# A graph-attention and mixture-of-experts kernel: every second low part of the scaled values made on GpSimd in place of VectorE

## The chip, the cores and the metric

One NeuronCore of a Trainium2 chip. The metric is the device time of one execution in microseconds; times of several executions are given by their median. Engines are named TensorE (PE in the profile), VectorE (DVE), ScalarE (ACT), GpSimd (POOL) and SyncE (SP, which here only issues DMAs).

## The reference

Two layers over 4096 tokens of 256 features. Each is a graph attention with a residual and a mixture of experts with a residual:

```python
x = x + gnn0(layernorm(x), adj)     # 4 heads of 64
x = x + moe0(layernorm(x))          # 8 experts, top 2, hidden 1024
x = x + gnn1(layernorm(x), adj)     # 8 heads of 32
x = x + moe1(layernorm(x))          # 8 experts, top 2, hidden 512

# a gnn: h = x @ W, for every head
e = leaky_relu(e_src[:, None] + e_dst[None, :], 0.2)
alpha = softmax(where(adj, e, -inf), over the neighbours)
out = alpha @ h                     # elu behind it in gnn0
```

Since exp(leaky_relu(s + d)) is one of two products of a factor of the row and a factor of the neighbour, the kernel needs only a 0/1 matrix (is s + d positive) and, for every head, the values h scaled with either factor. Those scaled values are f32 and go to TensorE as two f16 numbers: the high part is the value rounded to f16, the low part is the value less the high part.

## The kernel before, in words

The program is a row of blocks, one function each, and all engines meet at a barrier behind every block: `constants`; then for each layer `project` (tag L0p, L1p), the attention (L0a, L1a), `residual_gate` (L0g, L1g) and `experts` (L0e, L1e). Inside a block each engine runs its own list in the order written, and semaphores tie them together. No scheduler or planner decides anything.

`project` normalises the tokens, multiplies them with the weights, takes a maximum over all partitions on GpSimd (line 242) and scales. The change lies in its last part, a loop over NU = 2H units n: head h = n // 2 and factor g = n % 2, so 8 units of 128x2080 elements in layer 0 and 16 of 128x1056 in layer 1. "Step n" in the prediction is unit n. Three operations make a unit:

- `rise(n)` on VectorE: a small copy (line 465) and the multiply (line 466) into the f32 buffer TM[n % 2]; from n = 2 on it waits for `hi_done`, the high part of step n - 2, which reads the same buffer.
- the high part on ScalarE: TM cast into UV (line 370), `hi_done`.
- `low(n)` on VectorE: TM less the high part, into UV (line 473).

VectorE's order is rise(0), then for each n: rise(n), move, low(n - 1); and move, low(NU - 1) behind the loop.

`move` exists in layer 0 alone. There the block also turns the adjacency matrix: strips are loaded by SyncE (line 231), transposed on TensorE in halves (line 255), shifted from PSUM to the buffer blk by VectorE (even halves, line 418) and ScalarE (odd halves, line 335), and stored to `mask_t` in groups of 4 strips from ScalarE's queue (line 325). Two steps of the last part are one group. blk holds two groups, and a group's first move waits for the store of two groups before:

```python
if g >= 2:
    dve.wait_ge(m_stored[g % 2], 16 * (g // 2))
```

GpSimd in `project` clears a small tile and takes the maximum, nothing else. Its next arithmetic is at line 916 in `residual_gate` of layer 0, a subtraction of 1 from each of 8 groups of 128x1024, which VectorE's line 1007 waits for:

```python
for g in range(NG):
    pool.wait_ge(x_loaded[g], 16)
    nc.gpsimd.tensor_scalar(four(Y, g), four(Y, g), -1.0, None, ALU.add).then_inc(lowered, 1)
```

[...]

Of the kernel before, what the change touches and what calls it, by code (L numbers as in the profile page):

```python
# [8 lines left out]
ALU = mybir.AluOpType  # L9
# [43 lines left out]
def spaces(nc, ctx, tag):  # L53
    def sb(name, shape, dt):
        return ctx.enter_context(nc.sbuf_tensor(f"{tag}_{name}", shape, dt))

    def ps(name, shape, dt):
        return ctx.enter_context(nc.psum_tensor(f"{tag}_{name}", shape, dt))

    held = []  # L60

    def sem(name):
        held.append(nc.alloc_semaphore(f"{tag}_{name}"))
        return held[-1]

    def clear():
        if held:
            nc.clear_and_free_semaphores(held)
            nc.all_engine_barrier()  # L69

    ctx.callback(clear)
    return sb, ps, sem
# [66 lines left out]
def project(nc, tag, H, D, xv, w_rows, w_cols, a_src, a_dst, bias, ident, s_rows, UV, NEGD, BIGD, AL, BE, HB, mask=None, diagonal=None):  # L139
# [5 lines left out]
    NU = 2 * H  # L145
# [3 lines left out]
    with ExitStack() as ctx:  # L149
        sb, ps, sem = spaces(nc, ctx, tag)  # L150
# [20 lines left out]
        TM = sb("TM", [P, 2, NT, D1], F32)  # L171
# [4 lines left out]
        x_loaded = [sem(f"x_loaded{g}") for g in range(8)]  # L176
        stats, std, scaled, normed, turned, xt_ready, projected, h_out, dve_chain = (sem(n) for n in
            ("stats", "std", "scaled", "normed", "turned", "xt_ready", "projected", "h_out", "dve_chain"))
        s_ready, s_turned, s_out, s_stored, maxes, all_max, args, exps, risen, hi_done = (sem(n) for n in
            ("s_ready", "s_turned", "s_out", "s_stored", "maxes", "all_max", "args", "exps", "risen", "hi_done"))  # L180
        if mask is not None:
            adj, mask_t, ident16 = mask
            adj_v = adj.rearrange("(s q) j -> s q j", q=P)
# [54 lines left out]
        @block.gpsimd  # L238
        def _(pool):
            nc.gpsimd.memset(AB[:], 0.0).then_inc(zeroed, 1)  # L240
            pool.wait_ge(maxes, 1)
            nc.gpsimd.partition_all_reduce(MA[:], MX[:], P, bass.bass_isa.ReduceOp.max).then_inc(all_max, 1)

        @block.tensor
        def _(pe):
# [132 lines left out]
        def _(dve):  # L378
# [31 lines left out]
            def move(step):  # L410
                for m in halves(step):
                    if m % 2 == 0:
                        s = m // 2
                        g, a = divmod(s, A)
                        dve.wait_ge(flipped, m + 1)
                        if g >= 2:
                            dve.wait_ge(m_stored[g % 2], 16 * (g // 2))
                        nc.vector.tensor_scalar(blk[:, g % 2, 0:HALF, 2 * P * a:2 * P * (a + 1)].bitcast(U32), pm[:, 0].bitcast(U32),
                                                MASK_SHIFT, None, ALU.logical_shift_left).then_inc(moved_dve, 1)
# [40 lines left out]
            def rise(n):  # L460
                h, g = divmod(n, 2)
                if n >= 2:
                    dve.wait_ge(hi_done, n - 1)
                e = EX[:, g, :, h:h + 1]
                nc.vector.tensor_copy(TM[:, n % 2, :, D:D1], e)
                nc.vector.tensor_tensor(TM[:, n % 2, :, 0:D], HB[:, :, h * D:(h + 1) * D], e.broadcast_to([P, NT, D]),
                                        ALU.mult).then_inc(risen, 1)

            def low(n):
                h, g = divmod(n, 2)  # L470
                dve.wait_ge(hi_done, n + 1)
                dve.wait_ge(risen, n + 1)
                ch.link(nc.vector.tensor_tensor(UV[:, h, :, 2 * g + 1, :], TM[:, n % 2], UV[:, h, :, 2 * g, :], ALU.subtract))

            rise(0)
            for n in range(1, NU):
                rise(n)
                move(T + n - 1)
                low(n - 1)
            move(T + NU - 1)  # L480
            low(NU - 1)


def attention(nc, tally, tag, H, D, IB, s_rows, mask_t, UV, NEGD, BIGD, AL, BE, OUT):
# [823 lines left out]
def program(nc, x, adj, L0_gnn_W, L0_gnn_a_src, L0_gnn_a_dst, L0_ffn_Wg, L0_ffn_bg, L0_ffn_W1, L0_ffn_b1, L0_ffn_W2, L0_ffn_b2,  # L1308
# [13 lines left out]
    with ExitStack() as top:  # L1322
# [20 lines left out]
        for n, L in enumerate(layers):  # L1343
            tag, H, D = f"L{n}", L["H"], L["D"]
            with ExitStack() as layer:
                sbl, _, _ = spaces(nc, layer, tag)
                OUT = sbl("OUT", [P, NT, DM], F32)
                with ExitStack() as att:
                    sba, _, _ = spaces(nc, att, tag)
                    UV = sba("UV", [P, H, NT, 4, D + 1], F16)  # L1350
                    NEGD, BIGD, AL, BE = (sba(v, [P, NT, H], F32) for v in ("NEGD", "BIGD", "AL", "BE"))
                    s_rows = nc.dram_tensor(f"{tag}_s_rows", [T * H, 2 * P], F32).ap()
                    project(nc, tag + "p", H, D, L["x"], L["w_rows"], L["w_cols"], *L["a"], L["bias"], ident, s_rows, UV, NEGD, BIGD, AL, BE, OUT,
                            mask=(adj, mask_t, ident16) if n == 0 else None, diagonal=(mask_t, eye) if n == 1 else None)
                    attend = attention_split if n == 0 else attention
                    attend(nc, tally, tag + "a", H, D, L["IB"], s_rows, mask_t, UV, NEGD, BIGD, AL, BE, OUT)
                residual_gate(nc, tag + "g", L["x"], OUT, L["elu"], L["gamma"], L["beta"], L["wg"], L["bg"], ident, falls, tri, ones, firsts,
                              slots, turns, places, counters, own, spare, fresh, IDX, TEX, AFTER, xn_rows, y_rows[n])
            experts(nc, tally, tag + "e", L["HH"], L["w1"], L["b1"], L["w2"], L["b2"], L["gamma"], L["beta"], ident, IDX, TEX, AFTER, xn_rows, y_rows[n])
# [21 lines left out]
```

## Time and profile before

| | us |
|---|---|
| three runs | 2779.1, 2780.59, 2787.43 (median 2780.59) |
| the profiled execution | 2775.76 |
| its span, first to last instruction | 2773.5 |
| VectorE busy in the span | 1935.7 (70%) |
| GpSimd busy | 411.8 (15%) |
| ScalarE busy | 1449.1 (52%) |
| TensorE busy | 2299.5 (83%) |

All positions in the text are microseconds from the start of the span of the profiled execution, whose own time is 2.3 us above its span and 4.8 us under the median of the runs. A timeline row gives the start, the length, the engine, the line, the operation and what it writes and reads; in brackets stands how long the engine was idle ahead of it and who released it. Rows of the same line that follow each other are merged (x2, x8). An instruction's length can overlap the next one's start by about a tenth of a microsecond on VectorE and ScalarE.

### The profile page before, as it was taken

The numbers are of one execution on the slowest core, as the hardware profiler recorded it, in microseconds if no ns is written. First come the engines' busy times: TensorE is split into PE (matmuls) and PEld (weight loads), VectorE is DVE, ScalarE is ACT, GpSimd is POOL, SyncE is SP. The second block draws the span as 40 slices with busy tenths as digits, with TensorE's granted clock in tenths as the row PEclk, the third lists the DMA queues.
The fourth block names the chain that finished last, engine by engine and source line by source line (L and its number), as shares of the span: only waits on it lengthen the run. The fifth ranks groups of instructions, "written<-read, shape, count | busy, mean of one in ns | idle before, by whom it ended". The sixth has DMA issues, their size and how long they took to land. (4 is left out here: it accounts for less than half of the span.)

```text
span 2773.5 us, 87958 instructions
## 1 busy us (share of the span) xinstructions
PE 2299.5 (83%) x35590; PEld 2192.7 (79%) x35590; DVE 1935.7 (70%) x3131; ACT 1449.1 (52%) x1699; POOL 411.8 (15%) x325
## 2 busy tenths in 40 slices
PE   5659999999449999999561997987997996678887
PEld 4559999999439999999541997987997995567776
DVE  4868898989654444444276998997998997644444
ACT  4668787877412222221144876876876885222232
POOL 1000000000312333333100000000000000056664
PEclk9869999999559999999785999998999997589999
DMA  5751211110428222222302112123112103263333
GB/s 203 253 189 22 78 35 62 49 48 11 160 82 248 36 40 37 39 40 34 93 20 91 26 26 79 26 25 79 26 26 79 26 11 109 77 191 60 62 61 45
DMA packets 150346, 201.37 MB, mean 73 GB/s; under 512 B 22801, under 2 KB 108209, under 8 KB 149681
## 3 DMA queue, kind: packets, MB, share of 16 engines
q1 hardware_dynamic: 105776, 140.42, 17.3%
q0 software_dynamic: 27648, 38.36, 8.6%
q10 hardware_dynamic: 16512, 16.78, 1.7%
q8 instruction: 301, 4.93, 0.7%
q14 instruction: 109, 0.88, 0.1%
HBM read 140.79 MB, written 54.73 MB: 70 GB/s over the span
## 5 line engine op out<-in xcount | busy, mean ns | idle before, releaser
L641 PE MATMUL L1a_po<-L_UV,L1a_M 128*128 128x132 f16 x8192 | 735.4, 223 | 128.4 <-DVE L1a_M L583 113.1
L641 PEld LDWEIGHTS L1a_po<-L_UV,L1a_M 128*128 128x128 fp8e4 x8192 | 729.0, 99 | 115.5 <-issue 114.1
L643 PEld LDWEIGHTS L1a_po<-L_UV,L1a_MB 128*128 128x128 fp8e4 x8192 | 726.0, 99 | 29.7 <-issue 29.7
L643 PE MATMUL L1a_po<-L_UV,L1a_MB 128*128 128x66 f16 x8192 | 735.7, 194 | 12.3 <-issue 12.3
L554 ACT ACTIVATE L1a_SS<-L1a_SB,L_BIGD 128x1024 fp8e4<-128x1024 f32 x512 | 572.2, 1153 | 143.1 <-DVE L1a_M L583 132.3
L807 PE MATMUL L0a_po<-L_UV,L0a_M 128*128 128x130 f16 x4096 | 508.2, 220 | 37.9 <-DVE L0a_M L742 31.8
L810 PEld LDWEIGHTS L0a_po<-L_UV,L0a_M 128*128 128x128 fp8e4 x8192 | 507.4, 98 | 3.5 <-issue 3.5
L810 PE MATMUL L0a_po<-L_UV,L0a_M 128*128 128x65 f16 x8192 | 508.3, 195 | 0.2 <-issue 0.2
L708 ACT ACTIVATE L0a_SS<-L0a_SB,L_BIGD 128x1024 fp8e4<-128x1024 f32 x384 | 412.9, 1143 | 95.4 <-DVE L0a_M L742 95.4
L807 PEld LDWEIGHTS L0a_po<-L_UV,L0a_M 128*128 128x128 fp8e4 x4096 | 405.7, 99 | 36.0 <-issue 36.0
L573 DVE TENSOR_SCALAR L1a_SS<-L1a_SB,L_NEGD 128x1024 uint8<-128x1024 f32 x512 | 381.7, 746 | 34.8 <-issue 18.4
L583 DVE TENSOR_TENSOR L1a_M<-L1a_SS,L1a_MB 128x512 uint32<-128x512 uint32 x512 | 349.5, 683 | 37.6 <-PE L1a_po L643 22.0
L1251 ACT ACTIVATE L0e_GT<-L0e_HB 128x512 f32<-128x512 f32 x144 | 90.8, 630 | 411.5 <-DVE L0e_HB L1280 411.5
L1206 PEld LDWEIGHTS L0e_p<-L0e_XT,L0e_WS 128*128 128x128 f32 x2304 | 270.0, 193 | 6.4 <-issue 2.3
L1206 PE MATMUL L0e_p<-L0e_XT,L0e_WS 128*128 128x128 f32 x2304 | 270.6, 276 | 2.4 <-DVE L0e_WS L1270 2.4
L1217 PE MATMUL L0e_py<-L0e_W,L0e_GT 128*128 x1152 | 260.4, 379 | 0.0
L1217 PEld LDWEIGHTS L0e_py<-L0e_W,L0e_GT 128*128 128x128 f32 x1152 | 213.3, 190 | 26.1
L1165 POOL DMA_INDIRECT L1e_XS<-xn_rows,all_IDX x72 | 79.8, 1108 | 1008.3 <-POOLq L69 986.7
L1280 DVE TENSOR_TENSOR L0e_HB<-L0e_p,L0e_B 128x512 f32<-128x512 f32 x144 | 99.6, 691 | 146.1 <-PE L0e_p L1206 144.3
L740 DVE TENSOR_TENSOR L0a_M<-L0a_SS,L0a_MB 128x1024 uint32<-128x1024 uint32 x128 | 156.6, 1224 | 51.4 <-PE L0a_po L810 45.2
L1206 PEld LDWEIGHTS L1e_p<-L1e_XT,L1e_WS 128*128 128x128 f32 x1152 | 136.1, 194 | 62.1 <-DVE L1e_WS L1270 58.7
L1206 PE MATMUL L1e_p<-L1e_XT,L1e_WS 128*128 128x128 f32 x1152 | 147.7, 282 | 35.9 <-issue 30.6
(314 smaller groups left out, 2607.4 us busy)
## 6 DMA issues: line engine op xcount, KB each, us to landing
L0p_rows<-in_adj SPq DMA_DIRECT2D x32, 512.0 KB, 5.1
mask_t<-L0p_blk ACTq DMA_DIRECT2D x8, 2048.0 KB, 11.1
L0a_MB<-mask_t SPq DMA_DIRECT2D x16, 1024.0 KB, 6.1
L0e_W<-in_L_ffn_W SPq DMA_DIRECT2D x16, 1024.0 KB
L1a_SB<-L_s_rows SPq DMA_DIRECT2D x32, 512.0 KB, 8.5
L1a_MB<-mask_t SPq DMA_DIRECT2D x16, 1024.0 KB, 5.1
L0a_SB<-L_s_rows SPq DMA_DIRECT2D x16, 512.0 KB, 5.9
L1e_W<-in_L_ffn_W SPq DMA_DIRECT2D x16, 512.0 KB
```

What stands on the lines that cost most here:

```text
L554: nc.scalar.activation(SS[:, u % NS, :].bitcast(F8).rearrange("p (i b) -> p b i", b=2)[:, 0, :], SB[:, h % NSB, :], ACT.Sigmoid, bias=BIGD ...
L573: nc.vector.tensor_scalar(SS[:, u % NS, :].rearrange("p (i b) -> p b i", b=2)[:, 1, :], SB[:, h % NSB, :], NEGD[:, 2 * t + 1, h:h + 1], fl ...
L583: nc.vector.tensor_tensor(M1[:, u % NM, :].bitcast(U32), SS[:, u % NS, :].bitcast(U32), MB[:, t, :].bitcast(U32), ALU.bitwise_and).then_in ...
L641: nc.tensor.matmul(o[:, 0:2 * W], m1[:, u % NM, q, bi, bj], uv, start=j == 0 and at == 0, stop=j == NT - 1, skip_group_check=True)
L643: last = nc.tensor.matmul(o[:, 2 * W:3 * W], mb[:, t, q, bi, bj], uv[:, W:2 * W], start=False, stop=j == NT - 1, skip_group_check=True)
L708: last = nc.scalar.activation(SS[:, q % NS, tt, :].bitcast(F8).rearrange("p (i b) -> p b i", b=2)[:, b, :], SB[:, h % NSB, :], ACT.Sigmoid ...
L740: nc.vector.tensor_tensor(M1[:, q % NM].bitcast(U32), SS[:, q % NS].bitcast(U32), mb, ALU.bitwise_and).then_inc(cut, 1)
L807: nc.tensor.matmul(sums[:, h % 2, a, bi, 0:2, :], m1[:, q % NM, tt, a, bi, bj], u, start=j == 0 and bi == 0, stop=j == NT - 1, skip_group_ ...
L810: last = nc.tensor.matmul(sums[:, h % 2, a, bi, 2, :], m0[:, q % NM, tt, a, bi, bj], v[:, part, :], start=False, stop=j == NT - 1 and part ...
L1206: last = nc.tensor.matmul(p1[:, (s * HV + v) % 2, q, :], WS[:, s % 2, c, h:h + P], XT[:, s % 2, c, :], start=c == 0, stop=c == KC - 1)
L1217: last = nc.tensor.matmul(py[:, s % 2, 0:DM], GT[:, s % 2, h, :], w, start=h == 0, stop=h == HT - 1)
L1280: nc.vector.tensor_tensor(HB[:, (s * HV + v) % 2], p1[:, (s * HV + v) % 2], bias, ALU.add).then_inc(biased, 1)
```

## The change

GpSimd makes low(n) for every odd n, in both projections; VectorE keeps the even ones. GpSimd waits for the high part (which is itself behind the multiply) and raises a new semaphore `low_done`. VectorE's rise(n) of an odd n from 3 on, which overwrites the buffer that low(n - 2) reads, waits for it.

```diff
@@ gpsimd
             pool.wait_ge(maxes, 1)
             nc.gpsimd.partition_all_reduce(MA[:], MX[:], P, bass.bass_isa.ReduceOp.max).then_inc(all_max, 1)
+            for n in range(1, NU, 2):
+                pool.wait_ge(hi_done, n + 1)
+                nc.gpsimd.tensor_tensor(UV[:, n // 2, :, 3, :], TM[:, 1], UV[:, n // 2, :, 2, :], ALU.subtract).then_inc(low_done, 1)
@@ vector, rise(n)
                 if n >= 2:
                     dve.wait_ge(hi_done, n - 1)
+                    if n % 2:
+                        dve.wait_ge(low_done, n // 2)
@@ vector
             for n in range(1, NU):
                 rise(n)
                 move(T + n - 1)
-                low(n - 1)
+                if n % 2:
+                    low(n - 1)
             move(T + NU - 1)
-            low(NU - 1)
```

The order of instructions on VectorE in layer 1's projection, steps 1 to 4, as it was (COPY and TENSOR_TENSOR into TM are rise, TENSOR_TENSOR into UV is low; semaphore numbers are reused, so the waits carry layer 0's names):

```order
L465 COPY L1p_TM<-L1p_EX 128x32
L466 TENSOR_TENSOR L1p_TM<-L_OUT,L1p_EX 128x32x32
L473 TENSOR_TENSOR L_UV<-L1p_TM,L_UV 128x32x33 [waits L0p_risen,L0p_hi_done]
L465 COPY L1p_TM<-L1p_EX 128x32 [waits L0p_hi_done,L0p_dve_chain]
L466 TENSOR_TENSOR L1p_TM<-L_OUT,L1p_EX 128x32x32
L473 TENSOR_TENSOR L_UV<-L1p_TM,L_UV 128x32x33 [waits L0p_risen,L0p_hi_done]
L465 COPY L1p_TM<-L1p_EX 128x32 [waits L0p_hi_done,L0p_dve_chain]
L466 TENSOR_TENSOR L1p_TM<-L_OUT,L1p_EX 128x32x32
L473 TENSOR_TENSOR L_UV<-L1p_TM,L_UV 128x32x33 [waits L0p_risen,L0p_hi_done]
L465 COPY L1p_TM<-L1p_EX 128x32 [waits L0p_hi_done,L0p_dve_chain]
```

and as it is with the change (its lines stand 5 higher):

```order
L470 COPY L1p_TM<-L1p_EX 128x32
L471 TENSOR_TENSOR L1p_TM<-L_OUT,L1p_EX 128x32x32
L478 TENSOR_TENSOR L_UV<-L1p_TM,L_UV 128x32x33 [waits L0p_risen,L0p_hi_done]
L470 COPY L1p_TM<-L1p_EX 128x32 [waits L0p_hi_done,L0p_dve_chain]
L471 TENSOR_TENSOR L1p_TM<-L_OUT,L1p_EX 128x32x32
L470 COPY L1p_TM<-L1p_EX 128x32 [waits L0p_low_done,L0p_hi_done]
L471 TENSOR_TENSOR L1p_TM<-L_OUT,L1p_EX 128x32x32
L478 TENSOR_TENSOR L_UV<-L1p_TM,L_UV 128x32x33 [waits L0p_risen,L0p_hi_done]
L470 COPY L1p_TM<-L1p_EX 128x32 [waits L0p_hi_done,L0p_dve_chain]
L471 TENSOR_TENSOR L1p_TM<-L_OUT,L1p_EX 128x32x32
```

The low part of step 1 has gone from between the rises of steps 2 and 3, and rise 3 has a wait on `low_done` in its place.

GpSimd's order from the projection to the residual stage of layer 0, what was taken out and what was put in (ISA is a configuration instruction; the one of line 242 with operands is the maximum):

```order
 L242 ISA
 L242 ISA L0p_MA<-L0p_MX 128x5
+L245 ISA
+L245 TENSOR_TENSOR L_UV<-L0p_TM,L_UV 128x32x65 x4
 L149 UNCONDITIONAL_BRANCH
 L68 ISA x2
-L911 UNCONDITIONAL_BRANCH
-L916 ISA
-L916 TENSOR_SCALAR L0g_Y<-L0g_Y 128x1024 x8
-L827 UNCONDITIONAL_BRANCH
+L916 UNCONDITIONAL_BRANCH
+L921 TENSOR_SCALAR L0g_Y<-L0g_Y 128x1024 x8
```

The configuration instruction that stood at the start of the residual stage now stands behind the maximum in the projection. In layer 1 there is one more: before, GpSimd went from the maximum to the experts' indirect DMAs with none in between, and now one stands ahead of its 8 subtractions.

## Rows read from the trace of the kernel before

**Rows 1.** Busy time of each engine in the block of the second projection

```profile
1363.00:1489.70 126.70, 47.64 (x206) 35.59 (x206) 87.11 (x207) 51.87 (x93) 0.55 (x2) 0.70 0.18 54
```

**Rows 2.** Timeline of VectorE, last part of layer 1's projection

```profile
1454.20 1.22 DVE L466 TENSOR_TENSOR L1p_TM<-L_OUT,L1p_EX 128x1024 f32<-128x1024 f32 x1
1455.34 1.25 DVE L473 TENSOR_TENSOR L_UV<-L1p_TM,L_UV 128x1056 f16<-128x1056 f32 x1
...
1456.73 1.22 DVE L466 TENSOR_TENSOR L1p_TM<-L_OUT,L1p_EX 128x1024 f32<-128x1024 f32 x1
...
1459.25 1.22 DVE L466 TENSOR_TENSOR L1p_TM<-L_OUT,L1p_EX 128x1024 f32<-128x1024 f32 x1
...
1485.62 2.58 DVE L473 TENSOR_TENSOR L_UV<-L1p_TM,L_UV 128x1056 f16<-128x1056 f32 x2
```

**Rows 3.** Timeline of ScalarE there

```profile
1455.45 1.12 ACT L370 CAST L_UV<-L1p_TM 128x1056 f16<-128x1056 f32 x1 [1.42 <-DVE L1p_TM L466]
...
1485.74 1.12 ACT L370 CAST L_UV<-L1p_TM 128x1056 f16<-128x1056 f32 x1 [1.41 <-DVE L1p_TM L466]
```

**Rows 4.** Timeline of VectorE, last part of layer 0's projection

```profile
108.67 2.29 DVE L466 TENSOR_TENSOR L0p_TM<-L_OUT,L0p_EX 128x2048 f32<-128x2048 f32 x1
...
115.69 2.28 DVE L466 TENSOR_TENSOR L0p_TM<-L_OUT,L0p_EX 128x2048 f32<-128x2048 f32 x1
117.89 0.68 DVE L418 TENSOR_SCALAR L0p_blk<-L0p_pm 128x512 uint32<-128x512 uint32 x1
...
129.97 2.28 DVE L466 TENSOR_TENSOR L0p_TM<-L_OUT,L0p_EX 128x2048 f32<-128x2048 f32 x1
...
147.19 0.69 DVE L418 TENSOR_SCALAR L0p_blk<-L0p_pm 128x512 uint32<-128x512 uint32 x1 [0.65 <-DMA mask_t<-L0p_blk]
```

**Rows 5.** Timeline of ScalarE there (ACTq: its DMA issues)

```profile
107.38 1.97 ACT L370 CAST L_UV<-L0p_TM 128x2080 f16<-128x2080 f32 x1
...
117.69 1.02 ACT L335 ACTIVATE L0p_blk<-L0p_pm 128x1024 uint16<-128x1024 uint16 x1 [1.34 <-DMA mask_t<-L0p_blk]
...
156.03 0.54 ACTq L325 DMA_DIRECT2D mask_t<-L0p_blk  x1
```

**Rows 6.** Timeline of GpSimd and VectorE in layer 0's residual stage

```profile
721.79 1.23 DVE L1008 SCALAR_TENSOR_TENSOR L0g_Y<-L_OUT,L0g_Y 128x1024 f32<-128x1024 f32 x1
722.38 3.27 POOL L916 TENSOR_SCALAR L0g_Y<-L0g_Y 128x1024 f32<-128x1024 f32 x1
...
731.84 2.77 POOL L916 TENSOR_SCALAR L0g_Y<-L0g_Y 128x1024 f32<-128x1024 f32 x1
731.91 2.04 DVE L1008 SCALAR_TENSOR_TENSOR L0g_Y<-L_OUT,L0g_Y 128x1024 f32<-128x1024 f32 x1
...
742.92 1.23 DVE L1008 SCALAR_TENSOR_TENSOR L0g_Y<-L_OUT,L0g_Y 128x1024 f32<-128x1024 f32 x1
```

**Rows 7.** Timeline of GpSimd in the first block, constants

```profile
12.31 2.32 POOL L122 TENSOR_SCALAR_AFFINE_SELECT const_eye<-const_eye 128x512 f32<-128x512 f32 x1
14.70 0.61 POOL L125 CAST all_eye<-const_eye 128x512 fp8e4<-128x512 f32 x1
```

**Rows 8.** Timeline around layer 1's maximum

```profile
1443.68 0.17 DVE L445 TENSOR_REDUCE L1p_MX<-L1p_MT 128x1 f32<-128x16 f32 x1
...
1443.99 0.42 POOL L242 PARTITION_ALL_REDUCE L1p_MA<-L1p_MX  x1 [80.32 <-DVE L1p_MX L445]
```

**Rows 9.** Start of layer 0's residual stage: configuration, landing of the load of 707.66, timeline

```profile
L916 POOLq MODIFY_POOL_CONFIG  x2: 11/11/11, 707.7 to 707.8; - x2
...
DMA to landing us min/median/max: 5.2/5.2/5.2
...
716.86 2.80 POOL L916 TENSOR_SCALAR L0g_Y<-L0g_Y 128x1024 f32<-128x1024 f32 x1 [620.14 <-issue]
...
719.86 1.89 DVE L1007 SCALAR_TENSOR_TENSOR L0g_Y<-L0g_XR,L0g_Y 128x1024 f32<-128x1024 f32 x1 [12.07 <-POOL L0g_Y L916]
```

**Rows 10.** The page's DMA issues: KB each, median us to landing

```profile
mask_t<-L0p_blk ACTq DMA_DIRECT2D x8, 2048.0 KB, 11.1
```

More of the change, by code:

```diff
@@ L178, in project @@
             ("stats", "std", "scaled", "normed", "turned", "xt_ready", "projected", "h_out", "dve_chain"))
-        s_ready, s_turned, s_out, s_stored, maxes, all_max, args, exps, risen, hi_done = (sem(n) for n in
-            ("s_ready", "s_turned", "s_out", "s_stored", "maxes", "all_max", "args", "exps", "risen", "hi_done"))
+        s_ready, s_turned, s_out, s_stored, maxes, all_max, args, exps, risen, hi_done, low_done = (sem(n) for n in
+            ("s_ready", "s_turned", "s_out", "s_stored", "maxes", "all_max", "args", "exps", "risen", "hi_done", "low_done"))
         if mask is not None:
```

## The prediction

> **What bounds the kernel now.** I read first the busy times by stage. The program is a row of blocks with a barrier behind each, so a microsecond at the end of a block is one of the kernel. VectorE is busy 87.11 of the second projection's 126.70 us, GpSimd 0.55 [rows 1]. The change works in the last part of both projections, where a step n makes one scaled tile: VectorE multiplies (line 466), ScalarE rounds to the high part (line 370), VectorE subtracts for the low part (line 473).
>
> I read VectorE's timeline of that part. In layer 1 there are 16 steps and nothing else: multiply, low, multiply, low without a gap. Two steps are 1459.25 - 1454.20 = 5.05 us, and the last low part ends at 1485.62 + 2.58 = 1488.20 [rows 2]. ScalarE needs 1.12 us and waits for VectorE [rows 3]. So VectorE bounds this part alone.
>
> In layer 0 there are 8 steps, and between multiply and low part stand the mask moves (line 418). Two steps are 129.97 - 115.69 = 14.28 us [rows 4]. But ScalarE's move of a new group waits until 117.69 for the store of two groups before, and the last such wait reaches VectorE too, 0.65 us ahead of 147.19 [rows 4, 5]. VectorE's own move starts at 117.89, only 0.2 us behind that release: the stores of the mask are a second bound, 0.2 us below the first. The reader is to see that a faster VectorE wins next to nothing in layer 0, and all it saves in layer 1.
>
> **The change, part by part.** Every second low part (4 in layer 0, 8 in layer 1) leaves VectorE, and the multiply two steps on, which reuses its buffer, now waits for GpSimd. All turns on what GpSimd needs for one: P1 us for 128x1056 and P0 for 128x2080, two inputs. The trace has no such operation, and bounds it by rows. GpSimd's subtraction of a constant on 128x1024 takes 2.77 us [rows 6]; per element that is 2.85 for P1 and 5.62 for P0. The far ends are its cast, 0.61 for 512 elements (P1 1.26, P0 2.48), and its select, 2.32 for 512 (P1 4.79, P0 9.43) [rows 7].
>
> How it shares with VectorE shows in the residual stage. VectorE's addition of two tiles takes 1.23 us alone; where it came 0.07 us after GpSimd's operation it took 2.04, so it lost 0.82. Three other collisions give the same sum: VectorE is let in 0.89 us after GpSimd's start, though that runs for 2.77. The other way round, GpSimd's operation came at 722.38 into VectorE's of 721.79 and took 3.27, 0.50 more: it began at 722.88, 0.14 before VectorE's end at 723.02 [rows 6]. So the two take turns at the reading of operands, and 0.88 us is what GpSimd's reading of 1024 elements takes. Two inputs make 2 x 0.88 x 1056/1024 = 1.8 us a floor for P1 (3.6 for P0). I take the middle between this floor and the nearest row, P1 = 2.33 and P0 = 4.6, as two streams in are more than one and one subtraction is less than the two-stage scalar operation.
>
> [...]
>
> *Layer 1.* Take steps 3 to 5. The high part of step 3 ends at 1455.45 + 1.12 = 1456.57; GpSimd starts 0.14 us behind a VectorE release (1443.85 to 1443.99) [rows 3, 8], at 1456.71. VectorE's multiply of step 4 starts at 1456.73 [rows 2]: a tie. In my forecast VectorE has it, since it is dispatched from its own queue with no wait; GpSimd then begins at 1456.73 + 1.22 - 0.14 = 1457.81 and is done at 1460.14. Multiply 5 comes 0.14 later, at 1460.28, as multiply 4 does behind low 2 (1456.59 to 1456.73). The pair takes 6.08 instead of 5.05, so 7 pairs cost +7.2. At the end GpSimd starts at 1485.74 + 1.12 + 0.14 = 1487.00 [rows 3] and is done at 1489.33, 1.1 us behind the 1488.20 of before; the low part of step 14 on VectorE lies beside it. Layer 1: **+8.3 us**, or 8 x P1 - 10.3.
>
> *Layer 0.* The high part of step 1 ends at 107.38 + 1.97 = 109.35 [rows 5], inside multiply 2 (108.67 to 110.96), which is in its turn there for certain. GpSimd begins at 110.82 and is done at 115.42; multiply 3 starts at 115.56, where it was 115.69, and its move then finds the store landed at 117.69. From there multiply 4 starts half a pair (7.14) later, as before, and the next pairs would take 7.14 + 2.29 - 0.14 + 4.6 + 0.14 = 14.03 against 14.28; the stores hold them to what they were. The last low part on GpSimd ends near 158 us, and the block waits for its last mask store, issued at 156.03, where a store takes 11.1 us to land [rows 5, 10]. Layer 0: **0**, as long as P0 stays under 5.0. Above that multiply 3 is P0 - 4.73 late, each of two pairs P0 - 4.85 longer, and the 0.65 us wait ahead of 147.19 takes its part: 3 x P0 - 15.1.
>
> *Code loading.* The order shows a second effect. [...] Before, the switch back stood at line 916, at the start of the residual stage of layer 0: issued at 707.7, first subtraction at 716.86, VectorE waiting for it until 719.86 (12.07 us in all) though the first tile had landed at 707.66 + 5.2 = 712.9 [rows 9]. Now it stands in the projection, hidden. The stage starts 716.86 - 712.9 = 4.0 us earlier, and VectorE, ScalarE and TensorE follow at their old distances; ScalarE's exponentials are done for the first tile by then. Layer 0's stage: **-4.0 us**. A load takes at most the 9.1 us of line 916. In layer 0 it is issued behind the maximum, which multiplies 0 and 1 and low 0 need too, some 10 us before GpSimd's first subtraction. In layer 1 it is new: from 1444.4 [rows 8] to 1453.5 at most, where the first low part would begin at 1452.76 (5.05 before the 1457.81 of step 3). I take 0 and keep +0.7 for the range. ScalarE's and TensorE's own work is unchanged.
>
> **Sum:** +8.3 + 0 - 4.0 = +4.3 us. The profiled execution took 2775.76 us (span 2773.5), the median of the runs is 2780.59; the sum is put on the median: 2784.9 us. Some 0.3% (8.3 us) is what a measurement of this kernel can tell from no change.
>
> **The rivals.**
> (a) *GpSimd wins the tie in layer 1* (0.25). It reads from 1456.71 for 1.8 us, multiply 4 runs 1458.51 to 1459.73, multiply 5 starts at 1459.87: a pair of 5.67, +4.3 for seven, +1.1 at the end, -4.0: +1.4, 2782.0 us. For it: 0.02 us decide, and a collision 0.07 us apart went to GpSimd. Within it, VectorE could be shut out for GpSimd's whole operation (0.1 of the 0.25): multiply 4 then starts at 1459.04, the pair is 6.20, the sum 8.1 + 1.1 - 4.0 = +5.2, 2785.8 us. [...] The collisions of rows 6 speak against it: by it VectorE would have lost 2.7 us where it lost 0.82.
> (b) *GpSimd's subtraction is as slow as its scalar operation, and VectorE stands waiting for it* (0.22): the wait on the new semaphore takes the place of the work removed. P1 2.85 gives 8 x 2.85 - 10.3 = 12.5, P0 5.62 gives 1.8, less 4.0: +10.3, 2790.9 us, slower. It decides from P1 = 2.7 us up (P0 5.3: 11.3 + 0.8 - 4.0 = 8.1). For it: the 2.77 us row is the nearest one; against: it is a form with two operations. At the select's price it would be 28.0 + 13.2 - 4.0 = +37.2, 2817.8 us (0.05).
> (c) *The residual stage gives nothing* (0.08), if something that the trace does not show held its first subtraction: +8.3, 2788.9 us.
> (d) *GpSimd is quick* (0.05): at the cast's price a pair is 1457.81 + 1.26 + 0.14 - 1454.20 = 5.01, and the sum -4.2; only if the two did not collide at all would a pair lose its 1.25 us of low part, and the sum be -8.8 - 4.0 = -13. Since VectorE's three instructions in a pair and GpSimd's reading must take turns, layer 1 can hardly win.
>
> **How the numbers follow.** The forecast (VectorE wins the tie, P1 2.33) has 0.35, (a) 0.25, (b) 0.27 with the select's price, (c) 0.08, (d) 0.05. Point 2784.9. Range: from (d)'s -4.2 with a little for the scatter, 2775.5, to (b)'s 2790.9 with +0.7 for the late code and the scatter, 2794.0; outside are the select's price and a part of (d). Slower by over 0.3%: (b) and a third of (c), 0.3. Faster: (d) without collisions, 0.05. Within: 0.65.
>
> **What would show it.** GpSimd's subtraction 2.33 us on 128x1056 and 4.6 on 128x2080 beyond the time it stands behind VectorE; pairs of 6.1 us in layer 1 with VectorE idle ahead of every second copy (line 470), released by GpSimd; in layer 0 moves that still start at the stores' landings; the configuration instruction gone from the residual stage, whose first subtraction starts 5.2 us after the first load. It is wrong if the pairs of layer 1 come out under 5.05 us, if multiplies grow longer than 1.22 us (then GpSimd goes first), or if the residual stage is as long as before.

## The result, and the profile after

The changed kernel takes 2771.93 us in the median of 20 runs (2761.29 to 2782.49), the kernel before, run beside it, 2780.55 us (20 runs, 2774.74 to 2798.8). The ratio is 0.9965, 95% interval 0.9953 to 0.9978: 9.7 us less (6 to 13). A second set of runs gave 0.9966 (0.9952 to 0.9980). The forecast was 4.3 us more, 2784.9 us, in a range from 2775.5 to 2794.0; the measured time lies below the range, and a gain of over 0.3% had a chance of 0.05. A difference in microseconds behind a ratio is what the ratio is off 1, times 2780.5 us. Every ratio compares executions in the chip's usual state; a single one, of 6071.63 us in the second measurement of the version with the loading alone, was not in it and is left out.

The profiled execution after has a span of 2770.2 us, 3.3 below the one before, where the medians differ by 8.6: single executions of one kernel scatter by some 20 us. So the profiles are used below for the lengths of stages, and the ratios for the total.

**Where it lost, the second projection.** The window of its block, and the last part's own (columns: span, then busy time and count of PE, PEld, DVE, ACT and POOL; TensorE's granted clock; DMA share; GB/s):

```profile
1354.75:1486.75 132.00, 46.29 (x206) 34.34 (x206) 90.65 (x199) 51.88 (x93) 17.49 (x10) 0.69 0.17 52
...
1439.09:1485.30 46.21, 0.00 (x0) 0.00 (x0) 43.73 (x40) 17.84 (x16) 16.94 (x8) 0.50 0.00 0
```

The block was 126.70 us [rows 1]. VectorE has eight low parts less and is busy 90.65 us instead of 87.11. The timeline of a pair of steps in the last part says why:

```profile
1439.09 0.20 DVE L470 COPY L1p_TM<-L1p_EX 128x32 f32<-128x32 f32 x1
...
1442.88 0.20 DVE L470 COPY L1p_TM<-L1p_EX 128x32 f32<-128x32 f32 x1
1442.89 2.16 POOL L245 TENSOR_TENSOR L_UV<-L1p_TM,L_UV 128x1056 f16<-128x1056 f32 x1 [7.17 <-ACT L_UV L373]
1442.99 3.15 DVE L471 TENSOR_TENSOR L1p_TM<-L_OUT,L1p_EX 128x1024 f32<-128x1024 f32 x1
...
1450.67 1.21 DVE L471 TENSOR_TENSOR L1p_TM<-L_OUT,L1p_EX 128x1024 f32<-128x1024 f32 x1
...
1451.90 1.21 DVE L471 TENSOR_TENSOR L1p_TM<-L_OUT,L1p_EX 128x1024 f32<-128x1024 f32 x1
1451.92 2.35 ACT L373 CAST L_UV<-L1p_TM 128x1056 f16<-128x1056 f32 x2 [3.40 <-DVE L1p_TM L471]
1453.06 1.26 DVE L478 TENSOR_TENSOR L_UV<-L1p_TM,L_UV 128x1056 f16<-128x1056 f32 x1
1454.34 2.12 POOL L245 TENSOR_TENSOR L_UV<-L1p_TM,L_UV 128x1056 f16<-128x1056 f32 x1 [3.64 <-ACT L_UV L373]
1454.35 2.16 DVE L470 COPY L1p_TM<-L1p_EX 128x32 f32<-128x32 f32 x1
1456.42 1.21 DVE L471 TENSOR_TENSOR L1p_TM<-L_OUT,L1p_EX 128x1024 f32<-128x1024 f32 x1
...
1483.10 2.11 POOL L245 TENSOR_TENSOR L_UV<-L1p_TM,L_UV 128x1056 f16<-128x1056 f32 x1 [3.64 <-ACT L_UV L373]
```

GpSimd needs 2.11 us. It starts at 1454.34, VectorE's copy 0.01 us later, and the copy of 32 elements, 0.20 us when alone, lasts 2.16 us: VectorE stands until GpSimd is done. In the first pair the copy came first and the multiply took the loss, 3.15 us instead of 1.22, 1.93 more. No idle time stands ahead of VectorE's rows: it doesn't wait at the semaphore, it is shut out while "busy". From multiply 4 to multiply 6 the pair is 1456.42 - 1450.67 = 5.75 us instead of 5.05. Before, the first copy stood here:

```profile
1447.79 0.20 DVE L465 COPY L1p_TM<-L1p_EX 128x32 f32<-128x32 f32 x1
```

From there to the end of the last low part it was 1488.20 - 1447.79 = 40.4 us [rows 2], and is 1483.10 + 2.11 - 1439.09 = 46.1.

**Where it won.** First the residual stage of layer 0, its timeline and the landing of its first load:

```profile
703.91 4.41 SPq L898 DMA_DIRECT2D L0g_Y<-in_x  x8
...
707.56 17.60 POOL L921 TENSOR_SCALAR L0g_Y<-L0g_Y 128x1024 f32<-128x1024 f32 x6 [555.01 <-DMA L0g_Y<-in_x]
...
710.58 1.89 DVE L1012 SCALAR_TENSOR_TENSOR L0g_Y<-L0g_XR,L0g_Y 128x1024 f32<-128x1024 f32 x1 [6.53 <-POOL L0g_Y L921]
...
DMA to landing us min/median/max: 3.6/3.6/3.6
```

The configuration instruction is gone [rows 9] and the first subtraction starts as the load lands. VectorE waits 6.53 us instead of 12.07. Then, which no term of the sum had, the start of the program. GpSimd's timeline after, and the configuration instruction of line 101:

```profile
2.36 0.15 POOL L101 IOTA all_falls<- 128x8 f32 x1 [0.30 <-issue]
...
9.75 0.11 POOL L240 MEMSET L0p_AB<- 128x16 f32 x1 [1.11 <-POOLq L69]
...
L101 POOLq MODIFY_POOL_CONFIG  x2: 12/14/17, 2.3 to 2.3; - x2
```

Before, the same instruction at line 101 stood there too, and the same operation came out of it far later:

```profile
9.03 0.14 POOL L101 IOTA all_falls<- 128x8 f32 x1 [6.98 <-issue]
...
16.43 0.11 POOL L240 MEMSET L0p_AB<- 128x16 f32 x1 [1.12 <-POOLq L69]
...
L101 POOLq MODIFY_POOL_CONFIG  x2: 11/11/11, 2.1 to 2.1; - x2
```

The block of constants ends 6.7 us earlier (line 240 at 9.75, before at 16.43), with not one instruction of it changed. In the trace of before the configuration instruction stands at line 101 (2.1 us), at line 242 (16.7 us in layer 0, 1363.9 in layer 1) and at line 916 (707.7 us). In the trace after it stands at line 101 (2.3 us), at line 242 (9.8 and 1355.6 us) and at line 245, GpSimd's subtractions (93.2 and 1435.7 us).

### The profile page after: what moved, and what is told of

The parts are those of the page before. It is cut to its first block and busy times, and to the rows that moved or that the text cites. A ratio compares the mean times of both kernels' runs of the same rounds, so it can differ in the third digit from the quotient of the medians.

```text
span 2770.2 us, 87947 instructions
## 1 busy us (share of the span) xinstructions
PE 2301.4 (83%) x35590; PEld 2194.8 (79%) x35590; DVE 1933.2 (70%) x3119; ACT 1449.4 (52%) x1699; POOL 449.2 (16%) x337
```

## Theories

*Theory.* Both gains are a wait at GpSimd's switch from the maximum to its arithmetic, and which of the two ran last counts across the end of an execution. The prediction and the expectations call this wait code loading; the name is the author's assumption, as no trace shows what GpSimd does in it. Before, the maximum of layer 1 was the last of the two in an execution, and line 101 waited 6.98 us. Now subtractions stand behind that maximum, and line 101 waits 0.30 us. *Rival 1:* the gain comes from VectorE's freed low parts, and the start differs by chance. For layer 1, *theory:* GpSimd's subtraction shuts VectorE out for its whole length, as if it held a lock. *Rival 2:* VectorE waits for the semaphore.

## Experiments: code loading

First the two halves of the change. Both edits restrict it to one layer (here layer 0; for layer 1 `mask is None`):

```
+    shared = mask is not None
...
-            for n in range(1, NU, 2):
+            for n in (range(1, NU, 2) if shared else ()):
...
-                    if n % 2:
+                    if n % 2 and shared:
...
-                if n % 2:
+                if n % 2 or not shared:
                     low(n - 1)
             move(T + NU - 1)
+            if not shared:
+                low(NU - 1)
```

> GpSimd makes low parts in layer 0's projection alone; layer 1 is as before. Theory (GpSimd's loaded code outlives an execution, and moved code loading is the gain): the last code loaded is again the maximum's, so the first GpSimd operation of the program waits near 7 us as before; the residual stage of layer 0 is 5.7 us shorter, the last part of layer 0's projection about 1 us: 6.5 us faster than before, near 2774. Rival 1 (the gain comes from the low parts that VectorE no longer makes in layer 0, and the start differs by chance): the last part of the projection or the start shows it, not the residual stage, and the start can be either 2.4 or 9.0. Rival 2 (layer 1 gains): 0 to 2 us faster at most.

> GpSimd makes low parts in layer 1's projection alone; layer 0 is as before, with the configuration instruction in the residual stage. Theory: the program start is 6.7 us shorter (first GpSimd operation at 2.4 us instead of 9.0), the last part of layer 1's projection 5.8 us longer: about 1 us faster than before, 2779.7. Rival 1 (start differs by chance): the start is as before and the kernel 5.8 us slower, 2786. My forecast's price for layer 1 without the start: +8.3, 2788.9.

Layer 0 alone: ratio 0.9981 (0.9965 to 0.9998), 5.3 us less than before. Layer 1 alone: 0.9992 (0.9976 to 1.0008), 2.2 us less, where the interval holds no change but not the 5.8 us more of a start that moved by chance. The split by stage is the theory's (table below): layer 0 alone has a residual stage of 106.3 us and the late start, layer 1 alone the early start and a residual stage of 111.7 us.

Then the code loading with nothing else. All low parts are back on VectorE, and one subtraction of a single column, whose result nobody reads, stands behind the maximum (for one layer, under `if mask is None:` or its opposite):

```
             nc.gpsimd.partition_all_reduce(MA[:], MX[:], P, bass.bass_isa.ReduceOp.max).then_inc(all_max, 1)
+            pool.wait_ge(all_max, 1)
+            nc.gpsimd.tensor_tensor(SW[:], MA[:, 0:1], MA[:, 0:1], ALU.subtract).then_inc(switched, 1)
+            pool.wait_ge(switched, 1)
```

> All low parts stay on VectorE as before; one subtraction of 128x1 stands on GpSimd behind the maximum in both projections, so nothing but the code loading moves. Theory: start -6.7, residual stage of layer 0 -5.7, projections unchanged: 12.4 us faster than before, near 2768, and about 4 us faster than the change. Rival 1 (the gain is VectorE's freed low parts): no difference from before. Rival 2 (only the residual stage counts, the start is chance): -5.7, 2775.

> As before, with one subtraction of 128x1 on GpSimd behind the maximum in layer 1's projection alone. Theory (loaded code outlives the execution): only the program start moves, the first GpSimd operation starts at about 2.4 us, and the kernel is 6.7 us faster, near 2774; the residual stage of layer 0 keeps its configuration instruction and its 111.6 us. Rival (the start differs by chance or by the low parts' own code): no change, 2780.6, first operation at 9.0.

> As before, with one subtraction of 128x1 on GpSimd behind the maximum in layer 0's projection alone. Theory: only the residual stage of layer 0 is shorter, by 5.7 us; the last code loaded in an execution is still the maximum's, so the start is as before (9.0 us to the first GpSimd operation): 5.7 faster than before, 2775. Rival (the start's gain hangs on having a switch anywhere): also -6.7 at the start, 12.4 faster.

Both layers: 0.9949 (0.9933 to 0.9966), 14.2 us less than before. Layer 1 alone: 0.9973 (0.9958 to 0.9988), 7.5 less. Layer 0 alone: 0.9969 (0.9955 to 0.9984), 8.6 less, of which the profile places 4.9 in the residual stage. Three views follow: line 101 in the version with the subtraction in layer 1, the same in that with it in layer 0, and, for the length of the wait itself, GpSimd's timeline of layer 1 in the version with both:

```profile
L101 POOL IOTA all_falls<- x1: 143/143/143, 2.4 to 2.4; 128x8 f32 x1
...
  issue: 0.3, 1
```

```profile
L101 POOL IOTA all_falls<- x1: 136/136/136, 9.1 to 9.1; 128x8 f32 x1
...
  issue: 7.1, 1
```

```profile
1432.62 0.42 POOL L244 PARTITION_ALL_REDUCE L1p_MA<-L1p_MX  x1 [79.52 <-DVE L1p_MX L450]
1440.01 0.21 POOL L246 TENSOR_TENSOR L1p_SW<-L1p_MA 128x1 f32<-128x1 f32 x1 [6.97 <-issue]
```

An operation 1,400 us into the program decides when line 101, at 2 us, may start. Only an earlier execution can carry that. In all 16 profiles line 101's operation starts at 2.35 or 2.36 us where the last of the two in layer 1's projection was arithmetic (12), and at 8.87 to 9.11 where it was the maximum (4). The wait from the maximum to the arithmetic is 6.97 us here, and 6.80 to 8.26 us ahead of the 11 subtractions of one column in the seven profiles that have them. The wait from the arithmetic to a maximum is 5.97 us in the version below, and 6.80 us in its layer 0.

Then the opposite, the change with both gains taken away. A second, small maximum, which nobody reads, stands behind GpSimd's subtractions:

```
                 nc.gpsimd.tensor_tensor(UV[:, n // 2, :, 3, :], TM[:, 1], UV[:, n // 2, :, 2, :], ALU.subtract).then_inc(low_done, 1)
+            nc.gpsimd.partition_all_reduce(MB2[:], MX[:, 0:1], P, bass.bass_isa.ReduceOp.max).then_inc(switched, 1)
+            pool.wait_ge(switched, 1)
```

> The change as it is, with a second small maximum over the partitions on GpSimd behind its subtractions in both projections, so that the maximum's code is the last one loaded again. Nothing waits for it. Theory (moved and surviving code is the gain): both gains of code loading are gone, the first GpSimd operation starts near 9.0 us again and the residual stage of layer 0 has its configuration instruction and about 111.6 us; what is left is the projections' own price, +5.8 -1: about 5 us slower than before, near 2785. Rival (the gain comes from the low parts): still 8 to 9 us faster than before.

Ratio 1.0028 (1.0015 to 1.0041), 7.8 us slower than before. The start is back and so is the residual stage (111.7 us). My expectation was 3 us short of it, since "nothing waits for it" is not so. Line 101, then the timeline of layer 1's last part:

```profile
8.87 0.14 POOL L101 IOTA all_falls<- 128x8 f32 x1 [6.82 <-issue]
...
1492.99 2.11 POOL L247 TENSOR_TENSOR L_UV<-L1p_TM,L_UV 128x1056 f16<-128x1056 f32 x1 [3.64 <-ACT L_UV L377]
1501.07 0.38 POOL L248 PARTITION_ALL_REDUCE L1p_MB<-L1p_MX  x1 [5.97 <-issue]
1502.96 1.91 SPq L534 DMA_DIRECT2D L1a_SB<-L_s_rows  x3
```

The barrier at the end of the block waits for GpSimd, so the wait of 5.97 us and the maximum stand on the path there. That adds 1501.45 - 1495.10 = 6.35 us. With layer 1's +5.8 the stages would be 12.1 us longer than before; the ratio says 7.8 (4.2 to 11.4). That it is slower, and that both gains are gone, the run shows; the rest belongs to the open 3 us below.

The stage lengths of ten of the 16 profiles (us; start: until line 240's memset; last parts: from the first scaled tile to the first instruction of the stage behind):

```
                        start  last part L0  residual L0  last part L1   span    ratio to before
before                  16.43      73.4         111.6         50.3      2773.5
the change               9.75      72.1         105.9         56.2      2770.2   0.9965
the change, again        9.74      72.6         106.0         56.5      2763.4   0.9966
layer 0 alone           16.40      72.5         106.3         50.6      2770.1   0.9981
layer 1 alone            9.75      73.7         111.7         56.4      2769.2   0.9992
switch in both           9.75      73.8         106.2         50.3      2767.7   0.9949
switch in both, again    9.74      73.0         106.6         50.1      2762.0   0.9960
switch in layer 1        9.74      72.9         111.4         50.4      2764.8   0.9973
switch in layer 0       16.50      76.2         106.7         50.6      2777.0   0.9969
the change, two maxima  16.23      73.3         111.7         62.4      2784.6   1.0028
```

The start, the residual stage and layer 1's last part are steady to 1 us and follow the edits. Rival 1 has no row: the version without a single low part on GpSimd has both gains. Layer 0's last part scatters between 72 and 76 us over all profiles, with GpSimd's low parts and without.

## Experiments: the lock in layer 1

Four scaled tiles in flight instead of two, in layer 1 alone, so that the multiply need not wait for the low part of two steps before:

```
-        TM = sb("TM", [P, 2, NT, D1], F32)
+        NTM = 2 if mask is not None else 4
+        TM = sb("TM", [P, NTM, NT, D1], F32)
...
-                if n >= 2:
-                    dve.wait_ge(hi_done, n - 1)
+                if n >= NTM:
+                    dve.wait_ge(hi_done, n - NTM + 1)
                     if n % 2:
-                        dve.wait_ge(low_done, n // 2)
+                        dve.wait_ge(low_done, (n - NTM) // 2 + 1)
...
```

Every engine that reads or writes the tile goes by `n % NTM` instead of `n % 2` or 1.

> The change, with four scaled tiles in flight instead of two in layer 1's projection, so that VectorE's next multiply need not wait for GpSimd's low part of two steps before. Theory (GpSimd's subtraction shuts VectorE out for its whole length): the pair of steps stays near 5.7 us, since VectorE's three instructions (1.2 + 1.2 + 1.25) and GpSimd's 2.1 take turns however many buffers there are: same time as the change, 2772. Rival (the semaphore wait is what holds VectorE): the pair falls to 3.7 to 4 us, 8 pairs give 14 us: 2758.

Ratio 0.9962 (0.9948 to 0.9977), as the change. The timeline:

```profile
1451.85 1.21 DVE L472 TENSOR_TENSOR L1p_TM<-L_OUT,L1p_EX 128x1024 f32<-128x1024 f32 x1
...
1454.29 2.11 POOL L246 TENSOR_TENSOR L_UV<-L1p_TM,L_UV 128x1056 f16<-128x1056 f32 x1 [3.55 <-ACT L_UV L374]
1454.30 2.15 DVE L471 COPY L1p_TM<-L1p_EX 128x32 f32<-128x32 f32 x1
...
1457.60 1.21 DVE L472 TENSOR_TENSOR L1p_TM<-L_OUT,L1p_EX 128x1024 f32<-128x1024 f32 x1
```

1457.60 - 1451.85 = 5.75 us a pair, to the hundredth what it is with two tiles. Rival 2 falls: with the wait moved two steps away the pair is as long.

Two kernels change what GpSimd does for a low part in layer 1. The first adds a constant, so that the subtraction is left out of those low parts. The second makes each low part twice.

```
+                if mask is None:
+                    nc.gpsimd.tensor_scalar(UV[:, n // 2, :, 3, :], TM[:, 1], -1.0, None, ALU.add).then_inc(low_done, 1)
+                else:
...
+                if mask is None:
+                    nc.gpsimd.tensor_tensor(UV[:, n // 2, :, 3, :], TM[:, 1], UV[:, n // 2, :, 2, :], ALU.subtract).then_inc(twice, 1)
+                    pool.wait_ge(twice, n // 2 + 1)
```

> The change, but in layer 1's projection GpSimd adds a constant to the scaled tile (one input, 128x1056) in place of subtracting the high part, so the subtraction of those low parts is left out. It asks whether the length of the lock hangs on GpSimd's form of operation. Theory (an operation with two inputs keeps VectorE out for its whole length, one with a constant only for its first 0.9 us, as in the residual stage): GpSimd's operation takes 2.85 us, VectorE's multiply or copy beside it loses about 0.9 us, and the pair of steps is 2.5 + 2.85 + 0.14 = 5.5 us, VectorE idle on GpSimd's semaphore. Rival (VectorE is kept out for GpSimd's whole operation in this part, whatever the form): VectorE's instruction beside it loses 2.8 us and the pair is 2.5 + 2.85 + 1.2 = 6.5 us, 6 us more for the kernel than the change.

> The change, with GpSimd making each of its low parts in layer 1's projection twice. Theory (VectorE's 3.7 us and all of GpSimd's time are taken in turns): the pair goes from 5.75 to 5.75 + 2.11 = 7.86 us, the part is 8 x 2.11 = 16.9 us longer: about 2789. Rival (only a part of each operation excludes VectorE, the rest runs beside it): VectorE's multiply is done within GpSimd's 4.3 us, the pair is 2.5 + 4.3 + 0.2 = 7.0 us, the part about 10 us longer: 2782.

The constant: 0.9956 (0.9939 to 0.9974), last part 55.4 us against 56.5 for the change. Its timeline:

```profile
1451.50 2.92 POOL L246 TENSOR_SCALAR L_UV<-L1p_TM 128x1056 f16<-128x1056 f32 x1 [2.66 <-ACT L_UV L376]
1451.57 2.09 DVE L474 TENSOR_TENSOR L1p_TM<-L_OUT,L1p_EX 128x1024 f32<-128x1024 f32 x1
...
1454.52 0.20 DVE L473 COPY L1p_TM<-L1p_EX 128x32 f32<-128x32 f32 x1 [0.86 <-POOL L_UV L246]
...
1457.15 2.09 DVE L474 TENSOR_TENSOR L1p_TM<-L_OUT,L1p_EX 128x1024 f32<-128x1024 f32 x1
```

GpSimd's operation is longer, 2.92 us, yet the multiply beside it loses only 2.09 - 1.22 = 0.87 us. Then VectorE waits 0.86 us for the semaphore, and the pair is 1457.15 - 1451.57 = 5.58 us. This is the behaviour that the forecast had read off the residual stage [rows 6], and of the two forms run here it is that of the constant alone: with two tiles in, VectorE's copy of 0.20 us took 2.16.

Twice: 1.0025 (1.0012 to 1.0039), and 2783.7 against 2767.3 us for the change beside it, 16.4 us more, where 8 x 2.11 = 16.9 was expected. Its timeline:

```profile
1445.46 3.15 DVE L475 TENSOR_TENSOR L1p_TM<-L_OUT,L1p_EX 128x1024 f32<-128x1024 f32 x1
1447.60 2.98 POOL L249 TENSOR_TENSOR L_UV<-L1p_TM,L_UV 128x1056 f16<-128x1056 f32 x1
...
1450.68 0.20 DVE L474 COPY L1p_TM<-L1p_EX 128x32 f32<-128x32 f32 x1 [2.07 <-POOL L_UV L249]
...
1453.23 2.14 POOL L247 TENSOR_TENSOR L_UV<-L1p_TM,L_UV 128x1056 f16<-128x1056 f32 x1 [2.65 <-ACT L_UV L377]
1453.31 3.15 DVE L475 TENSOR_TENSOR L1p_TM<-L_OUT,L1p_EX 128x1024 f32<-128x1024 f32 x1
```

The pair is 1453.31 - 1445.46 = 7.85 us. The first subtraction shuts the multiply out (3.15 us). Between the two GpSimd operations VectorE gets in, and now GpSimd is the one that stands: its second takes 2.98 us, 0.87 more than alone. So in this pair whoever came first kept the other out.

## Experiments: repeats and the best version

> The changed kernel once more, beside the same runs of the kernel before as the two above. Theory: 8 to 10 us faster than before; first GpSimd operation at 2.4 us; last part of layer 1's projection 56.2 us, residual stage 105.9 us to within 1 us; lead of layer 0's projection (85.9 us in the first profile, 82.7 before) anywhere from 82 to 86, if that is scatter. Rival: the lead is 85.9 again and so belongs to the change.

> Low parts on GpSimd in layer 0's projection alone, and one subtraction of 128x1 behind the maximum in layer 1's projection. Theory: start -6.7, residual stage -5.7, layer 0's last part -1, layer 1 as before: 13.4 faster than before, near 2767, within 1 us or so of the version that moves the code loading alone. Rival (the lows of layer 0 are worth something on their own): 3 us or more faster than that version.

> The version that moves the code loading alone (all low parts on VectorE, one subtraction of 128x1 on GpSimd behind the maximum in both projections) once more. Theory: 12.4 us faster than before (ratio 0.9955, so 0.994 to 0.997), start 9.75 us, residual stage 106 us, last parts of the projections as before. Rival (the first measurement was lucky, the code loading is worth no more than the change's gain): ratio 0.9965 or above.

The change again: 0.9966, stages as in the table, and the lead of layer 0's projection (from line 240's memset to the first scaled tile) 83.8 us; it ran from 82.0 to 85.9 over all profiles, with 82.7 before, so the 85.9 of the first profile is scatter. GpSimd's low parts in layer 0 with the tiny subtraction in layer 1: 0.9953 (0.9937 to 0.9968), no better than the tiny subtraction in both. That version again: 0.9960 (0.9946 to 0.9975), 11.1 us less than before. Its two measurements give 14.2 and 11.1 us, the change's two 9.7 and 9.4. The intervals of single measurements overlap, but both pairs lie on the same side, and the profiles show the difference in place: 50.1 and 50.3 us for layer 1's last part against 56.2 and 56.5. **The best version leaves VectorE's low parts where they were and moves the code loading alone.**

## Experiments: are the last 3 us given back by the attention?

*Theory A:* TensorE rests longer ahead of layer 1's attention, and the attention is shorter for it. Its profiles lean that way: 828.6 us in the mean of seven with GpSimd's low parts in layer 1 (822.3 to 831.5), 831.9 of seven without (828.1 to 837.1). *Theory B:* scatter. The version with the loading alone, and in layer 1 each of VectorE's low parts made twice, or four times (with 3 for 1):

```
                 ch.link(nc.vector.tensor_tensor(UV[:, h, :, 2 * g + 1, :], TM[:, n % 2], UV[:, h, :, 2 * g, :], ALU.subtract))
+                for again in range(1 if mask is None else 0):
+                    ch.link(nc.vector.tensor_tensor(UV[:, h, :, 2 * g + 1, :], TM[:, n % 2], UV[:, h, :, 2 * g, :], ALU.subtract))
```

> The version that moves the code loading alone, with each of VectorE's 16 low parts in layer 1's projection made twice: the part in which TensorE rests is 16 x 1.29 = 20.6 us longer, and GpSimd has no part in it. Theory A (a longer rest of TensorE ahead of layer 1's attention is in part given back there): the attention is some 10 us shorter than its 831.9, as 822.3 was behind a part 17 us longer, and the total is 20.6 - 12.4 - 10 = 2 us less than before to 2 us more. Theory B (the 3 us not placed are scatter): the total is 20.6 - 12.4 = 8.2 us more than before, ratio 1.003, attention 828 to 837.

> As the kernel beside it, with each low part of layer 1's projection made four times: the part is 48 x 1.29 = 62 us longer. Theory A (rest given back at the same rate of about a half): 62 - 12.4 - 30 = 20 us more than before, ratio 1.007. Theory B (nothing is given back): 62 - 12.4 = 49.5 us more, ratio 1.018, attention 828 to 837.

Ratios 1.0030 (1.0012 to 1.0048) and 1.0180 (1.0158 to 1.0202): B's numbers for both, where A had at most 1.0007, and 1.007. The last parts were 71.0 and 112.3 us, 20.6 and 61.9 longer than before, and all of it stayed in the total. The attention took 823.6 and 830.1 us in the two profiles. The first is A's number and outside B's 828 to 837; but it is from an execution of 2780.24 us, 7 below the median of its kernel, as the 822.3 of each low part twice on GpSimd is from one 9 below its median. Behind the longest rest the attention was not short. Theory A falls by the totals; why single executions have a shorter attention is open.

## Why the prediction was wrong

- **The step that failed is the count of the switches.** "Before, the switch back stood at line 916": that was one of two. Line 101 waited too, 6.98 us, as the execution before had ended with the maximum as the last of the two. The forecast never asked what GpSimd had run last when the program began, and the trace of before had this idle time. The change removed it: -6.7 us, enough to turn the sign (4.3 - 6.7 = -2.4). The rest of the miss is 1.7 us in the residual stage, 2.5 in layer 1, and some 3 that no stage shows. That a switch loads code no run shows; they show the waits, 6.80 to 8.26 us from the maximum to a subtraction of one column, and 5.97 and 6.80 us from subtractions to a maximum.
- *The residual stage*, -4.0, gave -5.7. The wait at line 916 went as forecast, the size was off: the first subtraction came 3.65 us behind the issue of the load instead of the 5.2 that the sum took over from the trace of before. The load's landing scatters. In the 12 profiles without a configuration instruction at that place the first subtraction comes 3.6 to 4.8 us behind the issue; in the four with one the tile lands at 5.2, 4.5, 4.6 and 3.7 us. So the sum had taken the latest landing of all, and that a switch delays the DMA is not shown.
- *Layer 1*, +8.3, gave +5.8. VectorE did not win the tie; GpSimd did in every pair: all its 8 subtractions ran at 2.11 to 2.16 us, none held up. A term of the sum bears on it: with a release of 0.07 us in place of 0.14 its GpSimd comes at 1456.64, ahead of the multiply at 1456.73. This was rival (a) with the lock of the whole instruction, to which the text gave 0.1 because "the collisions of rows 6 speak against it". Those were of another form of operation: by a constant, GpSimd held VectorE for 0.87 us of 2.92, with two tiles in it held it for all of 2.11. That case's sum had pairs of 6.20 us; they are 5.75, as P1 is 2.11 and not 2.33, a release costs 0.07 us and not 0.14 (ScalarE's high part ends at 1454.27, GpSimd starts at 1454.34), and the pair's second multiply follows the first by 1.23 us (1450.67 to 1451.90) and not by 1.36.
- *P1 and P0*, 2.33 and 4.6, were 2.11 and 3.98, between the floor of 1.8 and 3.6 and the value taken. The middle was a choice, and 10 and 16% high. Of the four low parts in layer 0 three took 5.36 to 5.38 us, as they came into a multiply of VectorE's, and the last ran alone. Rival (b), with 0.27, had no part in it.
- *Layer 0*, 0, holds: its last part took 72.1 us for 73.4, within its scatter. VectorE does wait for the semaphore, and then, as said, for the mask's store:

```profile
105.98 5.36 POOL L245 TENSOR_TENSOR L_UV<-L0p_TM,L_UV 128x2080 f16<-128x2080 f32 x1 [12.73 <-ACT L_UV L373]
...
107.41 0.68 DVE L421 TENSOR_SCALAR L0p_blk<-L0p_pm 128x512 uint32<-128x512 uint32 x1
109.29 0.69 DVE L421 TENSOR_SCALAR L0p_blk<-L0p_pm 128x512 uint32<-128x512 uint32 x1 [1.19 <-PE L0p_pm L258]
111.45 0.20 DVE L470 COPY L0p_TM<-L0p_EX 128x32 f32<-128x32 f32 x1 [1.47 <-POOL L_UV L245]
...
115.10 0.69 DVE L421 TENSOR_SCALAR L0p_blk<-L0p_pm 128x512 uint32<-128x512 uint32 x1 [1.26 <-DMA mask_t<-L0p_blk]
...
148.57 3.98 POOL L245 TENSOR_TENSOR L_UV<-L0p_TM,L_UV 128x2080 f16<-128x2080 f32 x1 [8.39 <-ACT L_UV L373]
```

- *Rivals (c) and (d)* did not come. The late code in layer 1, for which +0.7 was kept, cost nothing: the configuration instruction stood at 1435.7, and the first subtraction started at 1442.89, 0.09 us behind the end of the high part that it waits for (1442.80).

The stages that moved add up to -6.7 - 5.7 + 5.8 = -6.6 us; the two ratios say -9.7 and -9.4, with -6.1 and -5.6 as the nearer ends of their intervals. For the version with the loading alone the sum is -12.4 and the ratios say -14.2 and -11.1. Some 3 us of the change's gain are thus not placed. All five other kernels with GpSimd's low parts in layer 1 took less than their stages add up to as well, by 1 to 5 us; the eight measurements without them lie from 4 us below their sums to 1 above. A single ratio is good to some 4 us, so only the common direction speaks for a cause. The one cause that was tried, TensorE's rest, is none; it stays open.

## What to carry to other kernels

- Count every switch of GpSimd between its maximum and its arithmetic around the whole loop of executions, the one at the program's start too. Here line 101 waited 6.98 us, as the execution before had ended with the maximum. One subtraction of 128x1 behind the maximum of layer 1 brought that to 0.30 us; its own wait of 6.85 us lay hidden inside the block, whose last part stayed at 50.4 us (50.3 before). At a block's end, ahead of the barrier, a wait of 5.97 us stood on the path.
- Work taken off VectorE and given to GpSimd saved nothing in layer 1, as GpSimd's subtraction of two tiles kept even VectorE's small copy out (2.16 us for 0.20). Read the busy time of the engine that was relieved: VectorE's grew from 87.11 to 90.65 us with eight low parts less, as it was shut out.
- A collision in the trace prices only the same form of operation: with a constant GpSimd cost VectorE 0.87 us, with two tiles in 1.93. Look for two inputs where two inputs are meant.

## What the runs showed of the hardware

- Line 101 waits 0.30 us in the 12 profiles whose layer 1 has arithmetic on GpSimd behind its last maximum, and 6.82 to 7.05 us in the four where the maximum is the last of the two. So something of it outlives an execution.
- How long GpSimd shut VectorE out went by its operation's form: for the whole 2.11 us with two inputs, 0.87 of 2.92 us with one and a constant.
- VectorE's moves of the mask read PSUM and ran at their usual length, 0.68 and 0.69 us, inside GpSimd's subtraction (107.41 and 109.29, while GpSimd was at work until 111.34), where in layer 1 even the copy of 32 elements from SBUF was shut out (2.16 us for 0.20). Both read one tile; whether PSUM as the source or something else makes the difference no run shows.
